# Expert weights dealt to the partitions in contiguous pieces, in a one-core ViT and mixture-of-experts kernel

## The diff under test

The hidden index and the token's dimension are dealt out differently: partition p holds rows `KC * p + k` of W1 (2 rows, 6 KB together) and rows `MC * p + k` of W2 (6 rows, 4.6 KB together), where it held rows `DC * k + p` and `128 * k + p`. To match, the turn reads every second column of the gathered rows, and block m of the up matmul takes every sixth column of W1, from m on.

```diff
--- before.py
+++ after.py
@@ -344,9 +344,9 @@
             sp.dma_start(rb_sb[:, GROUPS:], be.rearrange("g e -> (g e)").partition_broadcast(TC)).then_inc(ld_router, 16)
             sp.dma_start(b2_sb[0:ALL_E], eb2.rearrange("g e n -> (g e) n")).then_inc(ld_b2, 16)
 
-            ew1_v = ew1.rearrange("g e (k p) m -> (g e) p k m", p=DC)
+            ew1_v = ew1.rearrange("g e (p k) m -> (g e) p k m", p=DC)
             eb1_v = eb1.rearrange("g e m -> (g e) m")
-            ew2_v = ew2.rearrange("g e (k p) n -> (g e) p k n", p=128)
+            ew2_v = ew2.rearrange("g e (p k) n -> (g e) p k n", p=128)
 
 
             sp.dma_start(ew1_sb[0][0:DC], ew1_v[0]).then_inc(ew1_ready[0], 16)
@@ -738,14 +738,16 @@
 
             def turn(u):
                 for k in range(KC):
-                    last = pe.transpose(ps[0:DC, 4 + u, k * SLOTS:(k + 1) * SLOTS], xg[:, u, k * DC:(k + 1) * DC], ident)
+                    last = pe.transpose(ps[0:DC, 4 + u, k * SLOTS:(k + 1) * SLOTS],
+                                        xg[:, u].rearrange("s (p k) -> s k p", k=KC)[:, k], ident)
                 last.then_inc(xt_done, 1)
 
             def up(u, ms=range(MC)):
                 for m in ms:
                     o = ps[:, 2 * u + m // 4, (m % 4) * SLOTS:(m % 4 + 1) * SLOTS]
-                    mm(o, ew1_sb[u][0:DC, 0, m * 128:(m + 1) * 128], xt[0:DC, u, 0], True, False)
-                    last = mm(o, ew1_sb[u][:, 1, m * 128:(m + 1) * 128], xt[:, u, 1], False, True)
+                    hidden = ew1_sb[u][:].rearrange("p k (h m) -> p k m h", m=MC)[:, :, m]
+                    mm(o, hidden[0:DC, 0], xt[0:DC, u, 0], True, False)
+                    last = mm(o, hidden[:, 1], xt[:, u, 1], False, True)
                     if m in (3, MC - 1):
                         last.then_inc(mm1_done, 1)
 
```

## What the kernel has to compute

```python
for g in range(G):
    h = gelu(einsum('nd,edm->enm', xf, W1[g]) + b1[g][:, None, :], approximate=False)
    o = einsum('enm,emd->end', h, W2[g]) + b2[g][:, None, :]
    y = y + einsum('end,ne->nd', o, combine[:, g, :])
```

## Where the time went without the edit

| | |
|---|---|
| Time, median of 3 runs | 688.01 us (685.65 to 697.01) |
| Span of the profiled execution | 671.7 us |
| TensorE busy, matmul | 555.3 us (83%) |
| TensorE busy, weight load | 493.9 us (74%) |
| VectorE busy | 381.4 us (57%) |
| ScalarE busy | 196.1 us (29%) |
| GpSimd busy | 186.0 us (28%) |
| DMA packets | 85969, 104.51 MB |
| Chain that ended last | PE 45%, DMA 24%, DVE 15%, issue 8% |

### Profiler output for the unedited kernel

How to read it: one execution, slowest core, us unless ns; L and a number is a source line. 1 busy time by engine, 2 the same in 40 slices (tenths; PEclk the granted TensorE clock), 3 DMA queues, 4 the chain that set the end, 5 groups by cost and what they waited for, 6 DMA issues and landing times.

```text
span 671.7 us, 13811 instructions
## 1 busy us (share of the span) xinstructions
PE 555.3 (83%) x4094; PEld 493.9 (74%) x4094; DVE 381.4 (57%) x1161; ACT 196.1 (29%) x427; POOL 186.0 (28%) x203
## 2 busy tenths in 40 slices
PE   3078999979787626999999998999999999899782
PEld 1067658645454515999999998999999989899782
DVE  2035524568888697554666654666566555466417
ACT  0071222355876510222222222222222222122200
POOL 1006000233052221233333333333333333233302
PEclk9999999999999755998999998999999999899986
DMA  5670000000000013797989887999988888798961
GB/s 121 139 170 1 0 1 1 0 1 1 9 8 4 18 37 100 207 251 221 259 248 256 246 245 218 258 254 250 252 249 251 249 243 258 201 265 249 246 190 44
DMA packets 85969, 104.51 MB, mean 156 GB/s; under 512 B 6908, under 2 KB 69973, under 8 KB 85944
## 3 DMA queue, kind: packets, MB, share of 16 engines
q1 hardware_dynamic: 79368, 90.73, 48.8%
q0 software_dynamic: 6576, 13.48, 7.5%
HBM read 96.49 MB, written 7.69 MB: 155 GB/s over the span
## 4 chain that ended last, share of the span: by engine, by line
PE 45%; DMA 24%; DVE 15%; issue 8%; ACT 5%; SPq 1%; DVEq 0%; POOLq 0%
PE ps L437 41%; DMA xg<-xn_dram,fetch 19%; DMA pixels<-in_x_dram 4%; PE ps L741 2%; ACT vu_t L898 2%; DVE vu_t L1238 2%; DMA picks<-picks_dram 1%; DVE total L1511 1%; DVE e_sb L1254 1%; DVE e_max L1252 1%; DVE e_sb L1227 1%; DVE e_max L1225 1%; DVE hn L1115 1%; DVE list_sb L1446 1%; DVE fetch_f L1451 1%
## 5 line engine op out<-in xcount | busy, mean ns | idle before, releaser
L1042 POOL DMA_INDIRECT xg<-xn_dram,fetch x69 | 66.3, 961 | 152.7 <-DVE fetch L1453 101.5
L437 PE MATMUL ps<-xt,ew_even 96*128 96x128 f32 (+1 forms) x816 | 99.6, 279 | 1.6 <-DVE xt L1400 1.6
L437 PEld LDWEIGHTS ps<-xt,ew_even 96*128 96x128 f32 (+1 forms) x816 | 98.0, 195 | 2.1 <-DVE xt L1400 2.1
L1079 POOL DMA_INDIRECT picks_dram<-o_sb,store x66 | 65.8, 997 | 113.3 <-ACT o_sb L968 113.0
L437 PE MATMUL ps<-xt,ew_odd 96*128 96x128 f32 (+1 forms) x792 | 96.1, 278 | 0.8 <-DVE xt L1400 0.8
L437 PEld LDWEIGHTS ps<-xt,ew_odd 96*128 96x128 f32 (+1 forms) x792 | 95.1, 195 | 1.2 <-issue 1.2
L1440 DVE TENSOR_TENSOR place<-slot_rel,cst 98x1024 bf16<-98x1024 f32 x69 | 84.6, 1226 | 2.4
L968 ACT ACTIVATE o_sb<-ps,gate 128x192 f32<-128x192 f32 x66 | 27.8, 421 | 174.4 <-PE ps L437 174.4
L437 PE MATMUL ps<-ew_odd,ht 128*128 128x192 f32 x396 | 75.9, 345 | 0.0
L437 PE MATMUL ps<-ew_even,ht 128*128 128x192 f32 x396 | 71.6, 332 | 0.0
L950 ACT ACTIVATE ht<-ps 128x512 f32<-128x512 f32 x67 | 40.0, 597 | 106.0 <-PE ps L437 99.2
(11 more groups left out here) (226 smaller groups left out, 729.8 us busy)
## 6 DMA issues: line engine op xcount, KB each, us to landing
ew_even<-in_L_ffn_W_dram SPq DMA_DIRECT2D x67, 576.0 KB
ew_odd<-in_L_ffn_W_dram SPq DMA_DIRECT2D x66, 576.0 KB
picks<-picks_dram SPq DMA_DIRECT2D x16, 294.0 KB
pixels<-in_x_dram SPq DMA_DIRECT2D x16, 147.0 KB
w_sb<-in_L_tok_w_dram SPq DMA_DIRECT2D x3, 576.0 KB, 11.2
xg<-xn_dram,fetch POOLq DMA_INDIRECT x69
picks_dram<-o_sb,store POOLq DMA_INDIRECT x66
xn_dram<-hn SPq DMA_DIRECT2D x8, 73.5 KB
```

Source lines behind the costliest of these rows:

```text
L437: return pe.matmul(o, lhs, rhs, start=start, stop=stop)
L1042: pool.indirect_dma_start(xg[:, u], None, xn_dram, bass.IndirectOffsetOnAxis(fetch[:, u:u + 1], 0)).then_inc(xg_ready[u], 16)
L1079: pool.indirect_dma_start(picks_dram, bass.IndirectOffsetOnAxis(store[:, r:r + 1], 0), o_sb[:, u], None).then_inc(o_free[u], 16)
```

## Forecast, written ahead of the run

The prediction took the expert loop to be bound by the gather's loop (5.7 us) and TensorE's (5.2 us) at nearly one pace. Of 23.5 us TensorE idle it counted half, 12 us, back: 688 to 676 us, range 657 to 708.

## Timing with the edit

The changed kernel takes 863.59 us (median of 4 runs, 861.22 to 873.94) against 691.39 us for the kernel before (685.65 to 697.01, 4 runs). The span of the profiled execution went from 671.7 to 861.1 us, so the two traces differ by 189.4 us and the medians by 172; the profiled execution of the kernel before spans less than any of the timed runs took.

A forecast was written before the change was run, and what follows sets the result against it.

The forecast's parts named there:

- two loops of nearly the same pace: Expert loop: TensorE's own work at 5.2 us a tile, the gather of token rows with its turning at 5.7 us.
- has some room to grow: Up matmuls: 24 strided loads per tile, each hidden behind the matmul before it, matmuls starting every 118 ns; no time added.
- the strongest way to the other side: Up matmuls: strided loads at 160 ns, 42 ns more on 24 loads in 67 tiles, about 740 us; slower overall had 0.22.
- Its 118 ns: Up matmuls: the predicted interval between starts, 2.84 us over 24, taken as the time that hides a load.
- The gain that was counted: Expert loop: fewer weight packets let the gather meet less traffic; at most 23.5 us of TensorE idle returns, half counted: 12 us.
- half a microsecond less: Gather of token rows: if each gather loses this much, its loop falls from 5.7 to 5.2 us, about TensorE's own.
- larger packets make the gather wait longer: DMA engines: each gather packet waits longer behind a larger one in service, giving back part of the gain; no separate size.

## Afterwards

### Why the prediction was wrong

It forecast 676 us; the time is 863.59. The main cause is the strided load of W1 as the stationary operand: one load and matmul of the up stage takes 220 ns where it took 112, which is 170 us over the loop, and the low clock that comes with it adds about 50. The kernel with only this read changed, and everything else as before, took 866.94 us in its one run.

What bounds the kernel: the prediction saw two loops of nearly the same pace, TensorE at 5.2 us a tile and the gather at 5.7. That was right for the kernel before. After the change only TensorE's loop counts: it is busy for 555.38 of 555.40 us, a tile takes 8.5 us, and the gather, landing 3.6 us after its issue in the median, is not waited for in the loop.

The step that failed first: that the load hides behind the matmul before it "and has some room to grow". What room it had ended near 112 ns (with a step of 2 floats the pair took 118), and with the strided load it takes 220. The sum took no time for it. The prediction did name this as the strongest way to the other side, with 160 ns and 740 us, and gave all outcomes slower by over 2% only 0.22. There the mechanism was right and the size too small: 42 ns was put on each load, 108 was measured. Its 118 ns came from dividing the length of the group, 2.84 us, by 24; start to start it is 2.68 us, 112 ns.

In these kernels the time of a strided load follows the 16-byte pieces that its floats lie in. A step of 1 or 2 (32 or 64 pieces for 128 floats) gives 112 and 118 ns with its matmul, a step of 3 (96 pieces) 174 ns, a step of 4 and of 6 (128 pieces) 230 and 220 ns. The Trainium skill, SBUF — State Buffer, in the section on Door 1: The DMA port swizzle, says that SBUF has 16-byte cachelines and needs at least two accesses in one line to run at full bandwidth. The steps of 1 to 3 agree with it: two floats to a line were almost free, 118 ns, and fewer were not. The same passage gives 4 fp32 as how far one can stride for free; here the steps of 3 and 4 floats cost 174 and 230 ns, and the measurement decides.

A term that the prediction did not have: the clock. After the long up groups the granted clock falls to 1.2 GHz for about 3.5 us in every second tile, with TensorE busy throughout by its records. Down takes 3.38 us there instead of 1.95, 52 us over the loop with the turn's share. It happened in 33 of 65 tiles with a step of 6, in 32 of 65 with only the read strided, and in 1 of 65 with a step of 3, whose up group is 4.2 us long and not 5.3. So it comes with the strided read of step 6; what in it brings the clock down stays open.

The gain that was counted: the weight queue was to need less of the DMA engines, and the gather half a microsecond less. Both missed. Three quarters of the weight packets went away, but the queue's time per megabyte fell only by 6%: 74.9% of 300 us on 16 engines for 63.53 MB is 56.6 engine-us per MB, and with only the loads changed it was 62.2% for 55.86 MB, 53.4. And the gather became longer, not shorter: on the chain of waits its median went from 4.31 us to 5.35 us with only the loads changed. That kernel took 722.91 us against 686.19, 5.4% more. Over its 65 steps the loop lost 49.4 us there, 26.2 of them as more TensorE idle time ahead of the turning; the rest, 23.2, is more busy time, and 19 of 65 down groups ran at the low clock, nearly all behind such idle time, against 4 of 65. The prediction had the direction of this in a half sentence, that larger packets make the gather wait longer, and counted it as giving back part of a gain; it outweighed the gain. In the full change this cost is covered, since TensorE is slower still.

Why the new pieces delay the gather is not shown. The two share the 16 DMA engines, and each packet of weights now holds 4.6 KB instead of 1.2 on average. The Trainium skill, DMA: Bandwidth & Descriptors, in Queues, rings and completion order, says that an engine takes turns between its queues a whole packet at a time. If the packets that the profile counts are those of this rule, the gather waits longer behind longer ones, and its 1.0 us more has that direction. But the length alone does not give the size: with W1 in pieces of 6 KB instead of 3 and W2 as before the median was 4.41 us, and with W2 in 1.5 KB pieces besides (and the up matmuls at a step of 2 floats) it was already 5.17, close to the 5.35 of 4.6 KB pieces. When the weights' transfers start against the gather was not held fixed, so the cause stays open.

### What to carry to other kernels

Before a weight layout makes the stationary operand strided, count the 16-byte pieces that one load touches: two floats to a piece stayed nearly hidden behind a 128-column float32 matmul (118 ns against 112), one float to a piece doubled the period. Longer DMA pieces were no gain by themselves here: look at the queue's engine time per megabyte (here 6% less) and at the latency of the small transfer that shares the engines and is really waited for (here 1 us more). Read a matmul's period from start to start of groups, and give a price to "it still hides" before leaving it out of the sum.

### What the runs showed of the hardware

TensorE's granted clock fell to 1.2 GHz while the engine was busy without a gap by its records, in about half of the tiles (33 of 65), once the loads were at 220 ns. Where the up stage took 2.68 us it fell nearly always next to an idle stretch of 1.4 to 2.9 us ahead of a turn: 4 of 4 times in the loop of the kernel before, 17 of 19 with the new loads alone. A float32 load of 128 columns and its matmul of 128 columns took 112 ns with contiguous columns, 118 with a step of 2 floats, 174 with 3, 230 with 4 and 220 with 6. The turn's two loads of 96 columns, with a step of 2, took 0.04 us more in a tile, from start to start.
